# RWKV and FFN kernel on one core: r's mix summed by accumulating DMAs, and the second output of a step moved into the next step

## The chip, the core and the metric

The kernel runs on one core of a Trainium2 chip. The core has TensorE (matrix products, results in PSUM), VectorE, ScalarE and GpSimd, SyncE (SP), which here only issues transfers, and 16 DMA engines that move data between HBM and SBUF, or within SBUF. Every engine works through its own instructions in order; semaphores tie them to each other. The metric is the device time in microseconds (us). The kernel before takes 1563.31 us, the median of 3 runs (1563.0 to 1563.78).

## What is computed

A transformer block with modulated layer norms: an RWKV attention over x of 8 batches, 1024 tokens and 512 channels, then an FFN on the first 2048 tokens. The change is in the attention, which in short is

```python
h = layernorm(x) * (1 + ca) + sa
xx = pad(h, one token earlier)                   # h shifted by a token
xk = h * mix_k + xx * (1 - mix_k)
xv = h * mix_v + xx * (1 - mix_v)
xr = h * mix_r + xx * (1 - mix_r)
k, v = xk @ Wk.T, xv @ Wv.T
sr = sigmoid(xr @ Wr.T)
# over the tokens, with w = -exp(time_decay), u = time_first:
y = (e1 * aa + e2 * vt) / (e1 * bb + e2)         # states aa, bb, pp updated per token
x = x + ga * ((sr * y) @ Wo.T)
```

x is float32. The three mixes xk, xv and xr each need two scaled copies of h (one shifted by a token) and their sum.

## The kernel before

The attention is done in 16 steps of 512 tokens (`STEPS`), two per batch. Data lie transposed, channels on the partitions: `hT` [128, 4, 513] holds h of a step with one column of the step before in front, so that `hT[:, c, 1:513]` is h and `hT[:, c, 0:512]` is h shifted. `mix[m]` (m = 0, 1, 2 for k, v, r; in the profile `whole`) holds a mix in float32. Each mix is split into a leading part `mix_hi` (float32r) and a rest `mix_lo`, and TensorE forms every projection out of three products: hi by hi, lo by hi, hi by lo. Every step has two half passes, u = 2s and 2s + 1, each with 256 of the 512 channels.

In a step the engines do, for step s and the mixes of step s + 1:

- ScalarE: `modulate` (hT of s + 1), `mixprods` for each m (the copy of h scaled by mix, L633), `mix_leading` (L639), the weights of the state scans and of the output (`state_weights` L657 to L665, `output_weight`, L674 and L677), `evacuate_r` (L647, L649), logarithm and inverse of the denominator (L682, L687), and `rstd_of` and `normalise` of step s + 2 (L602, L604, L609).
- VectorE: `add_shifted` (L1317: shifted h times one_less_mix plus the scaled copy), `mix_rest` (L1324), the scans (`running_max` L1344, `denominator_states` L1355, `numerator_states` L1369), `kp` (L1348), products and sums of the states, `output` (L1388: `num` times the inverse, written to `yT`), `residual` (L1398), and the statistics of step s + 2.
- TensorE: the projections (L943 to L945, 24 matmuls of 512 columns for each m and half), the out projection of step s - 1 (L966, two groups of 16), and the transposes of step s + 2 (L923, two groups of 8).
- GpSimd issues accumulating DMAs: `add_states` (L478, 512 KB in SBUF, `num` += state) for each half pass and `add_to_out` (L484, two of 512 KB, into out in HBM). SP loads x, copies x into out and loads the gate rows.

The order on each engine is the order in which the code is written; nothing schedules it. Order and buffers are guarded by counting semaphores. `mixsum_ready` counts VectorE's sums, 12 a step. In the first and the last batch `batch(b, first, last)` is written out, the six in between are a hardware loop over the same code. The last step (15) has no step after it; in batch 7 the FFN's first chunks take the place of the statistics and of `normalise`. `y_first` holds the first FFN chunk and is not used before step 14. The FFN follows from some 860 us on.

Of the kernel before, what the change touches and what calls it, by code (L numbers as in the profile page):

```python
# [53 lines left out]
def network(nc, io, per, scratch, out):  # L54
# [7 lines left out]
    with ExitStack() as ctx:  # L62
# [174 lines left out]
        mixsum_ready = sem("mixsum_ready")  # L237
        mixhi_ready = sem("mixhi_ready")
# [103 lines left out]
        def _(sp):  # L342
# [46 lines left out]
            def batch(b, first, left):  # L389

                for h in range(2):
                    s = b * 2 + h
                    if first and h == 1:
                        sp.wait_ge(gate_rows_ready, 1)
                        sp.dma_start(scratch["gates"].rearrange("g b c -> b g c"), gate_rows).then_inc(gates_stored, 16)
                        sp.wait_ge(gates_stored, 16)
                        load_gate(b)
                    if not first and h == 1:

                        sp.wait_ge(res_ready, b * 8)  # L400
# [12 lines left out]
                    if left == 0 and h == 0:  # L413
                        for half in range(2):
                            sp.wait_ge(out_stored[half], NTOK // ST * 16)
                        load_y(0)
                        residual(s, 0, False)
                        residual(s + 1, 1, False)
# [39 lines left out]
        def _(pool):  # L458
# [20 lines left out]

            def add_to_out(step):  # L480
# [5 lines left out]

            for s in range(STEPS):
                for p in range(2):
                    add_states(s * 2 + p, p, p, s * 2 + p > 0)
                if s > 0:  # L490
                    add_to_out(s - 1)
# [14 lines left out]
        def _(act):  # L506
# [14 lines left out]
            def chunk_modulate(c, ks):  # L521

                p = c // 2
                if c == 0:
                    act.wait_ge(mod2_ready, 2)
                    act.wait_ge(mixsum_ready, STEPS * 12)
# [85 lines left out]
            def modulate(s, b, cs, first_step):  # L612
# [3 lines left out]
                if not first_step:  # L616

                    act.wait_ge(mixsum_ready, s * 12)
# [17 lines left out]
            def mix_leading(s, m):  # L636
                for k in range(0, CT, 2):
                    act.wait_ge(mixsum_ready, s * 12 + 4 * m + k + 2)
                    nc.scalar.activation(mix_hi[:, m, k:k + 2], mix[m][:, k:k + 2], ACT.Copy).then_inc(mixhi_ready, 1)  # L639
# [71 lines left out]
            mixprods(0, 2, range(CT), False)  # L711
            rstd_of(1)
            mix_leading(0, 2)
# [4 lines left out]
            def batch(b, first, last):  # L718
                for h in range(2):
# [25 lines left out]
                    if not last:  # L745
                        rstd_of(s + 2)
                        normalise(s + 2, h)
                    elif h == 0:
                        chunk_rstd(0)
                        chunk_normalise(0)  # L750
                    evacuate_r(u + 1, True)
# [3 lines left out]
                    inverse(u + 1, 1)  # L755
                    if ahead:
                        mixprods(s + 1, 2, range(CT), True)
                        state_weights(u + 2, 0)
                        mix_leading(s + 1, 2)
# [370 lines left out]
        def _(dve):  # L1130
# [164 lines left out]
            def shift(s, h, first_step):  # L1295

                if not first_step:
                    dve.wait_ge(mixsum_ready, s * 12)
# [158 lines left out]
            add_shifted(0, 2, range(CT))  # L1457
# [17 lines left out]
            def batch(b, first, last):  # L1475
                for h in range(2):
# [11 lines left out]
                    denominator(u, 0, 0)  # L1488
                    if ahead:
# [42 lines left out]
                    if ahead:  # L1532
                        add_shifted(s + 1, 2, range(CT))
                    output(u + 1, 1, 1, h, s, not first)
# [164 lines left out]
```

## Time and profile before

| | |
|---|---|
| median of 3 runs | 1563.31 us |
| profiled execution | 1564.54 us, its span 1562.8 us |
| busy, share of the span | TensorE 1498.3 us (96%), VectorE 1320.9 (85%), ScalarE 940.0 (60%), GpSimd 90.7 (6%) |
| L1317, VectorE, all three mixes | 192 instructions, 131.2 us, 746 ns each |
| L633, ScalarE, scaled copies | 192 instructions, 122.4 us, 710 ns each |
| L478, accumulating DMA in SBUF | 32 of 512 KB, 5.2 us from issue to landing (median) |
| L484, accumulating DMA to HBM | 30 of 512 KB, 5.8 us (median) |
| granted TensorE clock, mean | 0.982 of full |

The page cuts the span into 40 slices. In the first 20 or so, the attention, VectorE and TensorE stand at nine tenths and more; behind them, in the FFN, only TensorE does. A busy share says that an engine has little room, not which one the others wait for; that is in the waits and the timeline. Durations in a timeline overlap a little at their ends, so a sequence is measured from start to start.

### The profile page before, as it was taken

The numbers are of one execution on the slowest core, as the hardware profiler recorded it, in microseconds if no ns is written. First come the engines' busy times: TensorE is split into PE (matmuls) and PEld (weight loads), VectorE is DVE, ScalarE is ACT, GpSimd is POOL, SyncE is SP. The second block draws the span as 40 slices with busy tenths as digits, with TensorE's granted clock in tenths as the row PEclk, the third lists the DMA queues.
The fourth block names the chain that finished last, engine by engine and source line by source line (L and its number), as shares of the span: only waits on it lengthen the run. The fifth ranks groups of instructions, "written<-read, shape, count | busy, mean of one in ns | idle before, by whom it ended". The sixth has DMA issues, their size and how long they took to land.

```text
span 1562.8 us, 18649 instructions
## 1 busy us (share of the span) xinstructions
PE 1498.3 (96%) x6189; PEld 1134.5 (73%) x6189; DVE 1320.9 (85%) x1821; ACT 940.0 (60%) x1285; POOL 90.7 (6%) x88
## 2 busy tenths in 40 slices
PE   5799999999999999999999789999999999999997
PEld 3666776677766776667776468888888888888885
DVE  3799999999999999999986977777777777777777
ACT  4788888888888888888876643333333333333331
POOL 0000010100100011000100100000000000000011
PEclk9899999999999999999989989999999999999999
DMA  7013452434524354332645300000000000000044
GB/s 296 28 29 87 95 115 43 93 95 100 109 46 94 87 107 102 52 87 68 155 120 138 52 27 27 27 27 27 27 26 14 27 27 27 27 27 14 27 86 76
DMA packets 60436, 106.98 MB, mean 68 GB/s; under 512 B 5060, under 2 KB 21464, under 8 KB 60144
## 3 DMA queue, kind: packets, MB, share of 16 engines
q0 software_dynamic: 19168, 36.71, 15.8%
q1 hardware_dynamic: 41232, 69.81, 12.9%
q8 instruction: 20, 0.33, 0.1%
q14 instruction: 16, 0.13, 0.0%
HBM read 68.72 MB, written 37.78 MB: 68 GB/s over the span
## 4 chain that ended last, share of the span: by engine, by line
PE 45%; DVE 29%; ACT 13%; issue 10%; DMA 2%; DVEq 1%; SPq 0%; ACTq 0%; POOLq 0%
PE proj L818 6%; PE proj L820 6%; PE proj L819 6%; DVE state L1344 5%; DVE whole L1317 5%; PE proj L888 4%; PE proj L889 4%; PE proj L890 4%; PE misc L890 4%; PE misc L889 4%; PE misc L888 4%; ACT whole L633 3%; ACT state_bufs L660 2%; DVE kp_er L1348 2%; DVE out_weight L1379 2%
## 5 line engine op out<-in xcount | busy, mean ns | idle before, releaser
L943 PE MATMUL proj<-mix_hi,wT_hi 128*128 128x512 f32 x768 | 316.7, 412 | 3.8 <-DVE mix_lo L1324 3.8
L944 PE MATMUL proj<-mix_lo,wT_hi 128*128 128x512 f32 x768 | 302.1, 393 | 0.0
L945 PE MATMUL proj<-mix_hi,wT_lo 128*128 128x512 f32 x768 | 301.9, 393 | 0.0
L580 ACT ACTIVATE hq<-hq 128x512 f32<-128x512 f32 x128 | 80.6, 630 | 282.7 <-DVE hq L1215 147.6
L966 PE MATMUL misc<-wT,yT 128*128 128x512 f32 x512 | 226.8, 596 | 3.3 <-DVE xres L1398 3.3
L966 PEld LDWEIGHTS misc<-wT,yT 128*128 128x128 f32 x512 | 97.0, 191 | 115.7 <-issue 113.2
L818 PE MATMUL proj<-xq_hi,w1q_hi 128*128 128x512 f32 x448 | 175.8, 392 | 3.4 <-DVE xq_lo L1194 1.8
L943 PEld LDWEIGHTS proj<-mix_hi,wT_hi 128*128 128x128 f32 x768 | 146.3, 191 | 41.5 <-DVE mix_lo L1324 8.6
L820 PE MATMUL proj<-xq_hi,w1q_lo 128*128 128x512 f32 x448 | 174.4, 389 | 0.0
L944 PEld LDWEIGHTS proj<-mix_lo,wT_hi 128*128 128x128 f32 x768 | 146.5, 191 | 34.2 <-issue 5.1
L945 PEld LDWEIGHTS proj<-mix_hi,wT_lo 128*128 128x128 f32 x768 | 146.0, 190 | 31.2
L819 PE MATMUL proj<-xq_lo,w1q_hi 128*128 128x512 f32 x384 | 149.4, 389 | 0.0
L1317 DVE SCALAR_TENSOR_TENSOR whole<-hT,one_less_mix,whole 128x512 f32<-128x512 f32 x192 | 131.2, 746 | 3.9 <-ACT whole L633 3.8
L633 ACT ACTIVATE whole<-hT,chan 128x512 f32<-128x512 f32 x192 | 122.4, 710 | 0.0
L1324 DVE TENSOR_TENSOR mix_lo<-whole,mix_hi 128x1024 fp32r<-128x1024 f32 x96 | 113.1, 1220 | 8.8 <-ACT mix_hi L639 8.8
L639 ACT ACTIVATE mix_hi<-whole 128x1024 fp32r<-128x1024 f32 x96 | 97.6, 1048 | 18.1 <-DVE whole L1317 18.0
L1229 DVE TENSOR_TENSOR hq_lo<-hq,hq_hi 128x512 fp32r<-128x512 f32 x128 | 88.4, 691 | 18.1 <-ACT hq_hi L587 17.3
L818 PEld LDWEIGHTS proj<-xq_hi,w1q_hi 128*128 128x128 f32 x448 | 84.1, 188 | 23.5 <-issue 3.4
L820 PEld LDWEIGHTS proj<-xq_hi,w1q_lo 128*128 128x128 f32 x448 | 84.1, 188 | 17.6
L888 PE MATMUL proj<-w_hi,hq_hi 128*128 128x512 f32 x240 | 94.6, 394 | 1.3 <-ACT xq L534 1.1
L574 ACT ACTIVATE hq<-proj 128x512 f32<-128x512 f32 x32 | 19.1, 598 | 126.1 <-PE proj L820 126.1
L890 PE MATMUL proj<-w_hi,hq_lo 128*128 128x512 f32 x240 | 94.1, 392 | 0.0
(181 smaller groups left out, 2767.2 us busy)
## 6 DMA issues: line engine op xcount, KB each, us to landing
xin<-in_x SPq DMA_DIRECT2D x16, 1024.0 KB, 5.2
num<-state POOLq DMA_DIRECT2D x32, 512.0 KB, 5.2
out<-xres POOLq DMA_DIRECT2D x30, 512.0 KB, 5.8
w1q<-in_w SPq DMA_DIRECT2D x32, 256.0 KB, 2.8
w2raw<-in_w SPq DMA_DIRECT2D x16, 512.0 KB, 3.5
y_rest<-out SPq DMA_DIRECT2D x3, 1024.0 KB, 5.6
whole<-in_wmod SPq DMA_DIRECT2D x1, 2048.0 KB, 14.4
gate<-gates SPq DMA_DIRECT2D x8, 256.0 KB, 3.4
```

The lines of the kernel that those rows point to most:

```text
L633: nc.scalar.activation(mix[m][:, c], hT[:, c, 1:ST + 1], ACT.Copy, scale=per["chan"][:, m, c:c + 1]).then_inc(mixprod_ready, 1)
L818: nc.tensor.matmul(up[bank], hi, xq_hi[p][:, slot, k], start=(k == 0), stop=False)
L819: nc.tensor.matmul(up[bank], hi, xq_lo[p][slot][:, k], start=False, stop=False)
L820: last = nc.tensor.matmul(up[bank], lo, xq_hi[p][:, slot, k], start=False, stop=(k == HALF - 1))
L888: nc.tensor.matmul(down[t % 4], hi, whi[:, f], start=(f == 0), stop=False)
L889: nc.tensor.matmul(down[t % 4], hi, wlo[f], start=False, stop=False)
L890: last = nc.tensor.matmul(down[t % 4], lo, whi[:, f], start=False, stop=(f == FT - 1))
L943: nc.tensor.matmul(proj[m][:, i], hi, mix_hi[:, m, c], start=(c == 0), stop=False)
L944: nc.tensor.matmul(proj[m][:, i], hi, mix_lo[:, m, c], start=False, stop=False)
L945: last = nc.tensor.matmul(proj[m][:, i], lo, mix_hi[:, m, c], start=False, stop=(c == CT - 1))
L966: last = nc.tensor.matmul(misc[:, t % 2], yT[:, h, c, t * P:(t + 1) * P], per["wT"][:, MO - SPLIT, c], start=(c == 0), stop=(c == CT - 1))
L1317: nc.vector.scalar_tensor_tensor(out=mix[m][:, c], in0=hT[:, c, 0:ST], scalar=per["one_less_mix"][:, m, c:c + 1], in1=mix[m][:, c], op0=AL ...
```

## The change

For steps 0 to 14 r's mix is no longer summed by VectorE. ScalarE writes both scaled copies, h by mix into `mix[2]` and shifted h by one_less_mix into `y_first`, and GpSimd issues two accumulating DMAs per step, each over two of the four channel tiles (512 KB), that add `y_first` to `mix[2]`. `mix_leading` for m = 2 waits for them. On ScalarE `normalise` moves behind the inverse of the second half pass, and r's leading part ahead of the state weights. On VectorE the second output of a step moves behind `denominator(u, 0, 0)` of the next step. The last step's mix (15) stays as it was. `mixsum_ready` counts 8 a step now, and `shiftprod_ready` and `mix_added` are new.

```diff
+            def add_shifted_products(s):
+                for c in range(0, CT, 2):
+                    pool.wait_ge(mixprod_ready, s * 12 + 8 + c + 2)
+                    pool.wait_ge(shiftprod_ready, s * 4 + c + 2)
+                    pool.dma_start(mix[2][:, c:c + 2], y_first[:, c:c + 2], accum_op=ALU.add).then_inc(mix_added[c // 2], 16)
...
+            add_shifted_products(0)
             for s in range(STEPS):
-                for p in range(2):
-                    add_states(s * 2 + p, p, p, s * 2 + p > 0)
+                add_states(s * 2, 0, 0, s > 0)
+                if s < STEPS - 2:
+                    add_shifted_products(s + 1)
+                add_states(s * 2 + 1, 1, 1, True)
...
+            def shifted_products(s, old):
+
+                if old:
+                    act.wait_ge(in_psum[2], s * 2)
                 for k in range(0, CT, 2):
-                    act.wait_ge(mixsum_ready, s * 12 + 4 * m + k + 2)
+                    if old:
+                        act.wait_ge(mix_added[k // 2], s * 16)
+                    for c in range(k, k + 2):
+                        nc.scalar.activation(mix[2][:, c], hT[:, c, 1:ST + 1], ACT.Copy,
+                                             scale=per["chan"][:, 2, c:c + 1]).then_inc(mixprod_ready, 1)
+                    for c in range(k, k + 2):
+                        nc.scalar.activation(y_first[:, c], hT[:, c, 0:ST], ACT.Copy,
+                                             scale=per["one_less_mix"][:, 2, c:c + 1]).then_inc(shiftprod_ready, 1)
+
+            def mix_leading(s, m, by_dma=False):
+                for k in range(0, CT, 2):
+                    if by_dma:
+                        act.wait_ge(mix_added[k // 2], s * 16 + 16)
+                    else:
+                        act.wait_ge(mixsum_ready, s * 8 + 4 * m + k + 2)
                     nc.scalar.activation(mix_hi[:, m, k:k + 2], mix[m][:, k:k + 2], ACT.Copy).then_inc(mixhi_ready, 1)
...
-            mixprods(0, 2, range(CT), False)
+            act.wait_ge(const_ready, 3)
+            shifted_products(0, False)
             rstd_of(1)
-            mix_leading(0, 2)
+            mix_leading(0, 2, True)
             normalise(1, 1)
...
                     if not last:
                         rstd_of(s + 2)
-                        normalise(s + 2, h)
...
+                    if not last:
+                        shifted_products(s + 1, True)
                     evacuate_r(u + 1, True)
...
                     inverse(u + 1, 1)
+                    if not last:
+                        normalise(s + 2, h)
...
+                        if not last:
+                            mix_leading(s + 1, 2, True)
                         state_weights(u + 2, 0)
-                        mix_leading(s + 1, 2)
+                        if last:
+                            mix_leading(s + 1, 2)
...
                     denominator(u, 0, 0)
+                    if behind:
+                        output(u - 1, 1, 1, 1 - h, s - 1, False)
...
-                    if ahead:
+                    if ahead and last:
                         add_shifted(s + 1, 2, range(CT))
-                    output(u + 1, 1, 1, h, s, not first)
+                    if not ahead:
+                        output(u + 1, 1, 1, h, s, not first)
```

ScalarE, in the loop, from the products of v's mix to the state weights of the next step. Before (xin is the normalised x, kp_er the key part and the receptance, out_weight the denominator):

```order
L633 ACTIVATE whole<-hT,chan 128x512 x4
L601 ISA
L602 ACTIVATE lnv<-mv,eps 128x4
L603 REGISTER_ALU
L604 ACTIVATE rstd<-lnv 128x4
L609 ACTIVATE xin<-xin,nmr,rstd 128x512 x4
L647 ACTIVATE kp_er<-proj,r_floor 128x1024
L649 ACTIVATE kp_er<-kp_er,r_floor 128x1024
```

The same place in the kernel after, from rstd on:

```order
L617 ACTIVATE rstd<-lnv 128x4
L656 REGISTER_ALU
L658 ACTIVATE whole<-hT,chan 128x512 x2
L661 ACTIVATE y_first<-hT,one_less_mix 128x512 x2
L658 ACTIVATE whole<-hT,chan 128x512 x2
L661 ACTIVATE y_first<-hT,one_less_mix 128x512 x2
L678 ACTIVATE kp_er<-proj,r_floor 128x1024
L680 ACTIVATE kp_er<-kp_er,r_floor 128x1024
```

And a little further on there, between the inverse and the state weights:

```order
L713 ACTIVATE out_weight<-out_weight 128x1024
L718 ACTIVATE out_weight<-out_weight,log_shift 128x1024
L622 ACTIVATE xin<-xin,nmr,rstd 128x512 x4
L667 REGISTER_ALU
L670 ACTIVATE mix_hi<-whole 128x1024 x2
L684 REGISTER_ALU
L688 ACTIVATE state_bufs<-kp_er,neg_w 128x512
```

Eight copies stand where `normalise` stood, and `normalise` and r's leading part stand ahead of the state weights, where the four copies of `mixprods` (m = 2) were.

On VectorE the four L1317 and the L1388 behind them leave the place ahead of `mix_rest` of r; the L1388 now stands behind L1374 of the next step, ahead of the four L1317 of k's mix.

GpSimd, the transfers of steps 1 and 2. Before:

```order
L478 DMA num<-state 128x2x512 x4
L484 DMA out<-xres 128x2x512 x2
L478 DMA num<-state 128x2x512 x2
L484 DMA out<-xres 128x2x512 x2
L478 DMA num<-state 128x2x512 x2
```

After:

```order
L482 DMA num<-state 128x2x512
L488 DMA whole<-y_first 128x1024 x2
L482 DMA num<-state 128x2x512
L494 DMA out<-xres 128x2x512 x2
L482 DMA num<-state 128x2x512
L488 DMA whole<-y_first 128x1024 x2
```

Two transfers more stand ahead of the second `num` add of each step: six issues a step instead of four.

## Rows read from the trace of the kernel before

**Rows 1.** Windows, eight passes: start and end, length, busy by engine, clock, DMA, GB/s
```profile
334.10:729.50 395.40, 389.15 (x1537) 277.07 (x1536) 388.02 (x484) 335.19 (x432) 39.06 (x32) 1.00 0.40 85
```

**Rows 2.** Waits, 160 to 820 us: who waited for whom, total, times, longest
```profile
POOL out L484 <- issue: 54.7, 13, 4.8
...
PE misc L923 <- ACT hT L621: 10.1, 13, 0.9
```

**Rows 3.** Timeline of VectorE, one pass: start, length, instructions, idle before
```profile
241.08 2.46 DVE L1355 TENSOR_TENSOR_SCAN state<-state_bufs,state 128x512 f32<-128x512 f32 x2
...
259.57 1.22 DVE L1348 TENSOR_TENSOR kp_er<-proj,state 128x1024 f32<-128x1024 f32 x1
...
261.91 2.73 DVE L1317 SCALAR_TENSOR_TENSOR whole<-hT,one_less_mix,whole 128x512 f32<-128x512 f32 x4
264.55 1.22 DVE L1388 TENSOR_TENSOR yT<-num,out_weight 128x1024 f32<-128x1024 f32 x1
266.27 2.36 DVE L1324 TENSOR_TENSOR mix_lo<-whole,mix_hi 128x1024 fp32r<-128x1024 f32 x2 [0.50 <-ACT mix_hi L639]
...
268.62 2.46 DVE L1355 TENSOR_TENSOR_SCAN state<-state_bufs,state 128x512 f32<-128x512 f32 x2
...
284.49 1.22 DVE L1348 TENSOR_TENSOR kp_er<-proj,state 128x1024 f32<-128x1024 f32 x1
```

**Rows 4.** Timeline of ScalarE, the same pass
```profile
236.48 0.72 ACT L657 ACTIVATE state_bufs<-kp_er,neg_w 128x512 f32<-128x512 f32 x1 [1.65 <-DVE kp_er L1348]
...
243.24 2.55 ACT L633 ACTIVATE whole<-hT,chan 128x512 f32<-128x512 f32 x4
245.70 0.28 ACT L602 ACTIVATE lnv<-mv,eps 128x4 f32<-128x4 f32 x1
...
246.45 2.94 ACT L609 ACTIVATE xin<-xin,nmr,rstd 128x512 f32<-128x512 f32 x4 [0.23 <-DVE nmr L1292]
249.29 1.10 ACT L647 ACTIVATE kp_er<-proj,r_floor 128x1024 f32<-128x1024 f32 x1
...
252.45 1.06 ACT L639 ACTIVATE mix_hi<-whole 128x1024 fp32r<-128x1024 f32 x1 [0.88 <-DVE whole L1317]
...
254.91 1.06 ACT L682 ACTIVATE out_weight<-out_weight 128x1024 f32<-128x1024 f32 x1
...
257.06 2.55 ACT L633 ACTIVATE whole<-hT,chan 128x512 f32<-128x512 f32 x4
```

**Rows 5.** Timeline of TensorE, the same pass
```profile
238.35 7.03 PE L966 MATMUL misc<-wT,yT 128*128 128x512 f32 x16
...
263.01 1.03 PE L923 MATMUL misc<-ident,xin 128*128 128x128 f32 x8
...
270.32 1.32 PE L923 MATMUL misc<-ident,xin 128*128 128x128 f32 x8 [0.82 <-ACT hT L621]
```

**Rows 6.** Timeline of GpSimd, and landings of the seven L478 of 160 to 330 us
```profile
249.49 1.22 POOL L478 DMA_DIRECT2D num<-state  x1 [21.16 <-DVE state L1369]
254.92 1.22 POOL L484 DMA_DIRECT2D out<-xres  x1 [4.21 <-issue]
...
DMA to landing us min/median/max: 5.0/6.4/7.0
```

**Rows 7.** Timeline of SP's queue, the same pass
```profile
271.86 0.38 SPq L359 DMA_DIRECT2D xin<-in_x  x1
```

**Rows 8.** Timeline of ScalarE, start of the program
```profile
48.45 2.55 ACT L633 ACTIVATE whole<-hT,chan 128x512 f32<-128x512 f32 x4
...
56.72 2.00 ACT L639 ACTIVATE mix_hi<-whole 128x1024 fp32r<-128x1024 f32 x2
```

**Rows 9.** Timeline of VectorE, first pass
```profile
109.26 1.20 DVE L1466 TENSOR_SCALAR xres<-misc 8x1024 f32<-8x1024 f32 x1
...
120.14 1.27 DVE L1355 TENSOR_TENSOR_SCAN state<-state_bufs,state 128x512 f32<-128x512 f32 x1
```

More of the change, by code:

```diff
@@ L237, in network @@
         mixsum_ready = sem("mixsum_ready")
+        shiftprod_ready = sem("shiftprod_ready")
+        mix_added = [sem("mix_added0"), sem("mix_added1")]
         mixhi_ready = sem("mixhi_ready")
@@ L415, in batch @@
                             sp.wait_ge(out_stored[half], NTOK // ST * 16)
+                        for half in range(2):
+                            sp.wait_ge(mix_added[half], (STEPS - 1) * 16)
                         load_y(0)
@@ L525, in chunk_modulate @@
                     act.wait_ge(mod2_ready, 2)
-                    act.wait_ge(mixsum_ready, STEPS * 12)
+                    act.wait_ge(mixsum_ready, STEPS * 8 + 4)
                 elif c == 1:
@@ L616, in modulate @@
                 if not first_step:
-                    act.wait_ge(mixsum_ready, s * 12)
+                    act.wait_ge(mixsum_ready, s * 8)
+                    act.wait_ge(shiftprod_ready, s * 4)
                 for c in cs:
@@ L634, in mixprods @@
                                          scale=per["chan"][:, m, c:c + 1]).then_inc(mixprod_ready, 1)
-            def mix_leading(s, m):
+            def shifted_products(s, old):
+                if old:
+                    act.wait_ge(in_psum[2], s * 2)
                 for k in range(0, CT, 2):
-                    act.wait_ge(mixsum_ready, s * 12 + 4 * m + k + 2)
+                    if old:
[12 more added lines that the diff above has]
+                        act.wait_ge(mixsum_ready, s * 8 + 4 * m + k + 2)
                     nc.scalar.activation(mix_hi[:, m, k:k + 2], mix[m][:, k:k + 2], ACT.Copy).then_inc(mixhi_ready, 1)
@@ L755, in batch @@
                     inverse(u + 1, 1)
+                    if not last:
+                        normalise(s + 2, h)
                     if ahead:
-                        mixprods(s + 1, 2, range(CT), True)
+                        if last:
+                            mixprods(s + 1, 2, range(CT), True)
+                        if not last:
+                            mix_leading(s + 1, 2, True)
                         state_weights(u + 2, 0)
-                        mix_leading(s + 1, 2)
+                        if last:
+                            mix_leading(s + 1, 2)
                         output_weight(u + 2, 0, 0, True)
@@ L1297, in shift @@
                 if not first_step:
-                    dve.wait_ge(mixsum_ready, s * 12)
+                    dve.wait_ge(mixsum_ready, s * 8)
+                    dve.wait_ge(shiftprod_ready, s * 4)
                 if h == 0:
@@ L1456, in _ @@
             dve.wait_ge(bn_ready, 8)
-            add_shifted(0, 2, range(CT))
             aggregate()
```

## The prediction, made before the run

> **What bounds the kernel now.** Read the windows first. Between 334.10 and 729.50 us eight passes of the RWKV loop take 395.40 us, 49.43 each; in them VectorE is busy 388.02 and TensorE 389.15, both 98%, ScalarE 335.19, 85%, at full granted clock [rows 1]. Two engines are full, so the waits must tell which is followed. Of 13 passes TensorE stood still 10.1 us, 0.78 a pass, for hT, which ScalarE writes [rows 2]. The transposes after that wait take 1.32 us where the undisturbed group takes 1.03 [rows 5]. TensorE alone would therefore need 49.43 - 0.78 - 0.29 = 48.36 us a pass. VectorE's timeline shows its instructions end to end and one gap of 0.50 in the half pass from 259.57 to 284.49 [rows 3]; I take it that VectorE sets the pace and TensorE follows, through ScalarE. ScalarE has the gaps of an engine that is fed (0.88 before L639 at 252.45) [rows 4]. GpSimd only issues transfers: its `num` add at 249.49 is followed by the next issue at 254.92, with 4.21 us of idle that nothing but the queue itself explains [rows 6]; this happened in 13 passes, 54.7 us [rows 2]. I read it so that the second 512 KB transfer is not issued before the first has landed, 5.43 us after its issue.
>
> So no more than 49.43 - 48.36 = 1.07 us a pass can be won, whatever is taken off VectorE.
>
> **What is removed from VectorE.** The four L1317 products of r's mix, from 261.91 to 264.55, 2.64 us a pass [rows 3]. The L1388 product of the second half, 264.55 up to the next work, is moved behind the states of the next pass; 1.14 us goes from one place of the loop to another (1.22 long, the next instruction overlaps its end). VectorE's own work falls from 49.43 to 46.8 us a pass, below TensorE's 48.36. It is no longer the bound by itself. The moved output is wanted by TensorE's out projection, which in the next pass comes after two projections of 24 matmuls; this group stood at 238.35 [rows 5], a pass later 287.8, and the output now comes before the kp that ends at 285, so TensorE covers the move. In its new place, after 266.8, it also needs its `num` add landed, which below is at 265.
>
> **What is added to ScalarE.** Four scaled copies of the form of L633, four of which take 2.46 us (243.24 to 245.70) [rows 4], and y_first is written where VectorE read hT. ScalarE's work rises from 41.9 to 44.4 us a pass, still below the pass. But these stand in one chain now. From the end of kp (L1348), which frees ScalarE at 236.48, the new order gives, all by starts in [rows 4]: state and output weights 6.76 (236.48 to 243.24); products of v 2.46; rstd 0.52 (245.70 to 246.45 less the 0.23 of waiting); products and shifted products of r, 8 copies, 4.92; the receptance pair 2.28 (249.29 to 252.45 less 0.88); leading part of v 1.90 (a pair of 2.00 in [rows 8], less the 0.1 by which such operations overlap); logarithm and inverse 2.15 (254.91 to 257.06); normalise 2.84 (246.45 to 249.29); leading part of r 1.90; state weights 4.60 until VectorE's first scan starts (236.48 to 241.08, [rows 3, 4]). Sum 30.3 us. ScalarE waits for nothing in it if the adds have landed: kp of the next half pass ends at 260.79 [rows 3] and its state weights start at 236.48 + 25.7 = 262.2, 1.4 later than kp and than the 260.8 of before.
>
> Behind it comes VectorE alone, from that scan to the next kp that ends a pass: 268.62 to 285.76 is 17.14 [rows 3], and the moved output adds 1.14: 18.3. The loop closes: 30.3 + 18.3 = 48.6, against 49.28 for the same pass before (236.48 to 285.76). VectorE's first scan starts at 266.8 instead of 268.62, not at the 264.8 that its own work would allow: 2 us of the relief are lost to ScalarE. **Gain 0.7 us a pass**, 13 passes, 9.1 to 9.5; I take 9.3. TensorE, needing 48.36, still waits a little (0.3).
>
> **The two adds.** The first half's four copies end at 246.2 + 2.5 = 248.8. By the 5.43 of [rows 6] the first add lands at 254.3 and, if the second is queued behind it, that lands at 259.7. ScalarE wants them at 260.3 and 261.3, since normalise was put ahead: 1.5 us of slack, and ScalarE has nothing else queued that could run, since it works in order. The adds of `num` that landed between 160 and 330 took 5.0 to 7.0 us, median 6.4 [rows 6]; the long ones are those beside SP's load and copy from 271.86 on [rows 7], and the stretch of 248.8 to 260 has no transfer of SP. So I take 5.4. On GpSimd the second add stands ahead of `num` of the half pass: that was issued at 249.49 and goes to 259.7, lands at 265; the two `out` adds follow at 265 and 271, the next `num` at 277, landed by 284 even at 7.0, wanted at 287 (the kp at 285 and the two residual parts behind it, 2.3). Six issues of 5.4 to 6 are 34 us of a pass of 48.6: the queue has room, and the chain behind the waiting issues has 3 us of slack. The landings also come later for SP, whose copy of x into out waits for an `out` add; it stood right behind the load at 271.86 and goes to 277, wanted a pass later.
>
> The Trainium skill, "DMA: Bandwidth & Descriptors", section "Anatomy of one DMA", gives 2.0 us plus the bytes at 436 GB/s, an estimate of 3.2 us for 512 KB. The trace disagrees: no add of that size here landed under 5.0. By the page both adds would have landed by 255.3 and the start-up below would cost 2 us less; the sum stays with the rows.
>
> **Start-up.** Here nothing covers the adds. ScalarE's copies start at 48.45 [rows 8]: first half at 50.9, landed at 56.3; second landed at 61.7, its leading part done at 62.7. Before, that pair started at 56.72 and was done at 58.7. So the first kp comes 4.0 us later (if the two adds overlap, the second half being ready at 53.4, 1.2 later). The first pass gives most of it back: VectorE there ran 1 us ahead of where the new ScalarE chain lets it (the pass has no residual product before), so +5.0 at the gate products; from those (109.26) to the scan (120.14) it has 10.88 us of work [rows 9], now less 2.64 and 1.14, 7.1. The scan starts at 121.4, **+1.2**.
>
> **Sum.** +1.2 at the first pass, -9.3 over 13 passes. At the end TensorE goes on from hT, which came 1.7 us after VectorE's scan started (268.62 to 270.32, [rows 3, 5]) and now comes 2.9 after (the scan starts 0.24 after the state weights; output weights 6.76 - 4.36 = 2.4, and 0.7 of the first modulate, taken like one of the four L609 [rows 4]): **+1.2**. From there on (step 15 is mixed in the old way) TensorE runs nearly without waits to the end of this stage and the FFN is untouched. Net -6.9 us; with half the distance to the overlapped adds, -7.3. The profiled execution took 1564.54 (span 1562.8 and 1.74 around), 1.2 above the median 1563.31. The difference is applied to the median: **1556 us**.
>
> **Rivals.**
> (a) The adds overlap and TensorE's own 48.36 is the bound: 13 x 1.07 = 13.9 less 0.8 at start: 1550 to 1553. For: VectorE's and ScalarE's loop is only 0.2 above it. Against: the 4.21 us of idle of the queue.
> (b) An add takes 6.4, the median above: 248.8 + 12.8 = 261.6 against 261.3, and with the hand-over about 0.5 us a pass of ScalarE waiting in the closed chain, 6.5, and 2.0 at start: 1564. No change.
> (c) TensorE's waits are not what I think, and it would need about 49.0 by itself: half of the gain goes, 1560 to 1561.
> (d) **Slower.** The two adds, queued one behind the other, take 7.0 each, the longest of that row: landed at 262.8 plus the issue, ScalarE waits 1.7 us a pass in front of the state weights, VectorE after it, TensorE after both. 13 x 1.7 = 22.1 and 3.2 at start: 1581. It decides from 6.5 us per add on, where the slack and then the gain are used up; every 0.1 us costs 2.6. For: no row shows an add with both sides of 4 KB per partition in one piece. Against: same bytes, quiet stretch.
> (e) It doesn't relieve VectorE, because the freed time is refilled by waiting for ScalarE: that is the 2 us above; if ScalarE's copies at another offset of hT ran longer, 0.1 us each is 0.4 us a pass, 1561.
>
> **How the numbers follow.** Forecast 0.52, with own range 1553 to 1559; (a) 0.16; (b) 0.08; (c) and (e) 0.10; (d) 0.14. What a measurement can tell from no change is 0.2%, 3.1 us, so faster is under 1560.2: forecast, (a) and some of (c): 0.72. Same: 0.11. Slower: (d) and the upper part of (b), 0.17. The range 1549.5 to 1564 leaves out (d) and little of (a).
>
> **What would show it.** In the windows a pass of 48.6 to 48.8, VectorE busy some 46 us, ScalarE 44.4. In the waits: VectorE's first scan (old L1355) waiting for ScalarE's L665 about 2 us a pass, a new line; TensorE's wait for hT down to 0.3; no wait of ScalarE's leading part for a transfer. On GpSimd the second add 5.4 us after the first with idle time put down to issue. In the start a wait of ScalarE of some 5 us for the second add. Wrong would be: ScalarE's leading part of r waiting for a DMA in every pass (d), a pass of 48.4 with TensorE at no wait (a), VectorE waiting for `num`, which would mean that GpSimd's queue has become the chain.

## The result, and the profile after

| | before | after |
|---|---|---|
| median | 1563.15 us (4 runs, 1562.72 to 1563.78) | 1549.41 us (4 runs, 1547.62 to 1550.36) |
| ratio | | 0.9908, interval 0.9896 to 0.992 |
| profiled execution, span | 1564.54, 1562.8 us | 1550.17, 1548.4 us |

The change gains 13.7 us. The forecast was 1556, a gain of 7.3, and the time lies 0.1 under the range. The sign and the place of the gain were as forecast; the forecast had about half of its size.

The windows over the same eight passes, in the columns of [rows 1]:

```profile
328.40:714.98 386.58, 386.57 (x1537) 277.72 (x1536) 366.87 (x453) 350.39 (x464) 52.90 (x48) 1.00 0.51 109
```

A pass takes 48.32 us (before 49.43). VectorE fell from 98% to 95% busy and TensorE, the same 1537 matmuls, stands at 100%. The page's chain that ended last agrees with that at first sight; before it gave TensorE 45%, VectorE 29%, ScalarE 13% and issue 10%:

```profile
PE 89%; DVE 5%; ACT 4%; issue 1%; DMA 1%; SPq 0%; DVEq 0%; ACTq 0%; POOLq 0%
```

The waits of 160 to 820 us (engine and line, whom it waited for, total, times, longest), to be set beside [rows 2]:

```profile
POOL whole L488 <- ACT y_first L661: 283.1, 24, 22.0
...
POOL out L494 <- issue: 122.4, 27, 5.0
...
DVE state L1395 <- ACT state_bufs L696: 26.4, 13, 2.1
...
PEld misc L962 <- ACT hT L635: 2.3, 12, 0.2
```

VectorE's first scan now waits for ScalarE's state weights, 2.0 us a pass: the new line that the prediction named, at the size that it gave. TensorE's wait for hT, 0.78 a pass, is down to 0.2. No wait of ScalarE for an add is left in the passes. In VectorE's timeline (start, length, instruction, idle before) the pass that answers to [rows 3] has one hole:

```profile
256.11 1.23 DVE L1388 TENSOR_TENSOR kp_er<-proj,state 128x1024 f32<-128x1024 f32 x1
257.25 1.28 DVE L1438 TENSOR_TENSOR xres<-misc,gate 128x512 f32<-128x512 f32 x2
258.45 2.35 DVE L1364 TENSOR_TENSOR mix_lo<-whole,mix_hi 128x1024 fp32r<-128x1024 f32 x2
260.72 0.16 DVE L1343 COPY hT<-hT 128x4 f32<-128x4 f32 x1
262.98 2.46 DVE L1395 TENSOR_TENSOR_SCAN state<-state_bufs,state 128x512 f32<-128x512 f32 x2 [2.10 <-ACT state_bufs L696]
```

In ScalarE's timeline the same place shows who is late. It has no hole from the kp that frees it at 233.02 to this scan:

```profile
233.02 0.72 ACT L688 ACTIVATE state_bufs<-kp_er,neg_w 128x512 f32<-128x512 f32 x1 [1.65 <-DVE kp_er L1388]
...
242.66 1.32 ACT L658 ACTIVATE whole<-hT,chan 128x512 f32<-128x512 f32 x2
243.89 1.32 ACT L661 ACTIVATE y_first<-hT,one_less_mix 128x512 f32<-128x512 f32 x2
...
247.58 1.09 ACT L678 ACTIVATE kp_er<-proj,r_floor 128x1024 f32<-128x1024 f32 x1
...
256.61 1.99 ACT L670 ACTIVATE mix_hi<-whole 128x1024 fp32r<-128x1024 f32 x2
258.50 0.71 ACT L688 ACTIVATE state_bufs<-kp_er,neg_w 128x512 f32<-128x512 f32 x1
```

GpSimd's timeline is where the trace contradicts the prediction. Both adds go out, 2.54 us apart; only the transfers behind them have the idle time that [rows 6] showed:

```profile
245.80 0.91 POOL L488 DMA_DIRECT2D whole<-y_first  x1 [22.01 <-ACT y_first L661]
248.34 0.87 POOL L488 DMA_DIRECT2D whole<-y_first  x1 [1.63 <-ACT y_first L661]
250.56 1.20 POOL L482 DMA_DIRECT2D num<-state  x1 [1.35 <-issue]
256.14 1.22 POOL L494 DMA_DIRECT2D out<-xres  x1 [4.38 <-issue]
262.14 1.20 POOL L494 DMA_DIRECT2D out<-xres  x1 [4.77 <-issue]
```

The second add waited for ScalarE's copies and not for the first add. The page's list of DMA issues has the size and the median time from issue to landing:

```profile
num<-state POOLq DMA_DIRECT2D x32, 512.0 KB, 5.4
whole<-y_first POOLq DMA_DIRECT2D x30, 512.0 KB, 4.6
```

**Where the 14.4 us of span went.** The starts of kp mark the program's progress. Before, the first, the fourth, the thirtieth and the last of them:

```profile
62.87 1.23 DVE L1348 TENSOR_TENSOR kp_er<-proj,state 128x1024 f32<-128x1024 f32 x1
...
136.24 1.22 DVE L1348 TENSOR_TENSOR kp_er<-proj,state 128x1024 f32<-128x1024 f32 x1
...
777.77 1.22 DVE L1348 TENSOR_TENSOR kp_er<-proj,state 128x1024 f32<-128x1024 f32 x1
...
837.53 1.22 DVE L1348 TENSOR_TENSOR kp_er<-proj,state 128x1024 f32<-128x1024 f32 x1
```

And after:

```profile
63.59 1.22 DVE L1388 TENSOR_TENSOR kp_er<-proj,state 128x1024 f32<-128x1024 f32 x1
...
135.10 1.22 DVE L1388 TENSOR_TENSOR kp_er<-proj,state 128x1024 f32<-128x1024 f32 x1
...
762.32 1.22 DVE L1388 TENSOR_TENSOR kp_er<-proj,state 128x1024 f32<-128x1024 f32 x1
...
823.40 1.23 DVE L1388 TENSOR_TENSOR kp_er<-proj,state 128x1024 f32<-128x1024 f32 x1
```

| stretch | forecast | measured |
|---|---|---|
| up to the first kp | +4.0 | +0.7 |
| from there to the fourth kp (first pass) | -2.8 | -1.9 |
| 13 passes | -9.3 | -14.3 |
| last pass | +1.2 | +1.3 |
| FFN | 0 | -0.3 |
| sum | -6.9 | -14.4 |

### The profile page after: what moved, and what is told of

Its sections match the earlier page's. It is cut to its first block, busy times and chain, and to the rows that moved or that the text cites. A ratio compares the mean times of both kernels' runs of the same rounds, so it can differ in the third digit from the quotient of the medians.

```text
span 1548.4 us, 18688 instructions
## 1 busy us (share of the span) xinstructions
PE 1494.2 (96%) x6189; PEld 1136.6 (73%) x6189; DVE 1281.5 (83%) x1761; ACT 969.0 (63%) x1345; POOL 116.6 (8%) x118
## 4 chain that ended last, share of the span: by engine, by line
PE 89%; DVE 5%; ACT 4%; issue 1%; DMA 1%; SPq 0%; DVEq 0%; ACTq 0%; POOLq 0%
PE misc L1005 13%; PE proj L982 10%; PE proj L983 10%; PE proj L984 10%; PE proj L857 6%; PE proj L859 6%; PE proj L858 6%; PE proj L927 4%; PE proj L929 4%; PE proj L928 4%; PE misc L929 4%; PE misc L928 4%; PE misc L927 4%; PE misc L962 2%; DMA whole<-in_wmod 1%
## 5 line engine op out<-in xcount | busy, mean ns | idle before, releaser
L1395 DVE TENSOR_TENSOR_SCAN state<-state_bufs,state 128x512 f32<-128x512 f32 x64 | 78.7, 1271 | 33.2 <-ACT state_bufs L696 32.7
L929 PE MATMUL misc<-w_hi,hq_lo 128*128 128x512 f32 x240 | 93.4, 389 | 0.0
```

The source lines that it names most:

```text
L929: last = nc.tensor.matmul(down[t % 4], lo, whi[:, f], start=False, stop=(f == FT - 1))
```

## The experiments

In what follows a pass is measured from one second-half kp to the next, between 250 and 730 us; two kinds alternate, and the mean is given. Theory A: the adds are hidden, and what ends the pass after is TensorE or, as close, the loop over ScalarE and VectorE; relief of VectorE paid because ScalarE's order was changed with it.

### What ends the pass after

**TensorE lighter.**

```diff
-                                nc.tensor.matmul(proj[m][:, i], hi, mix_lo[:, m, c], start=False, stop=False)
+                                if m != MR:
+                                    nc.tensor.matmul(proj[m][:, i], hi, mix_lo[:, m, c], start=False, stop=False)
```

> The kernel after, in which TensorE leaves out the second of the three products of r (rest by leading part), 16 matmuls of 0.227 us, 3.6 us a pass less. Theory A (TensorE the bound, the loop of ScalarE and VectorE 0.1 us behind it): the passes go from 48.3 to 48.24 or little less, 1 to 2 us in 13 passes, plus the stretches at both ends where only TensorE is followed, up to 3.6 for each of some 3 steps: 1537 to 1547, and VectorE's waits for ScalarE stay at 2.1. If TensorE were the bound by a wide margin: 13 x 3.6 = 47 us less, 1502.

Measured 1552.9 (ratio 0.993, 0.9916 to 0.9943). The pass is 48.32, as in the kernel after, though TensorE has 16 matmuls less in it. The windows of the steady passes and of the pass behind them, in the columns of [rows 1]:

```profile
250.00:730.00 480.00, 457.36 (x1757) 318.61 (x1756) 455.38 (x561) 435.84 (x578) 65.22 (x59) 0.98 0.51 109
730.00:820.00 90.00, 85.75 (x336) 62.02 (x336) 71.75 (x87) 62.19 (x79) 10.54 (x9) 0.87 0.57 142
```

TensorE now has 22.6 us of idle in 480 and nothing got shorter. So in the kernel after TensorE isn't the bound, though its busy share says 100% and the chain 89%. VectorE's wait of 2.0 us a pass for ScalarE is still there. The expectation was wrong: this is the loop that the prediction had named. The time even rose: in the stretch behind the passes the granted clock is 0.87 (0.92 in the kernel after), the last pass is 62.8 long where it was 61.1, and the last kp comes at 825.25, 1.9 late. The thirtieth kp still comes at the same time (762.40 against 762.32), so this is all in the last pass, in which TensorE stands still for 4.2 us.

**The output back at its old place.**

```diff
-                    if behind:
-                        output(u - 1, 1, 1, 1 - h, s - 1, False)
...
-                    if not ahead:
-                        output(u + 1, 1, 1, h, s, not first)
+                    output(u + 1, 1, 1, h, s, not first)
```

> The kernel after, with the second output of a step put back to its old place on VectorE, behind the residual and ahead of the rest of r's mix. Theory A: TensorE alone now sets the pace, 48.3 us a pass, and the loop of ScalarE and VectorE (48.24 in the trace after) runs just under it; VectorE idles 2.1 us a pass ahead of the scan, so the output is free there: 1549, within 1.5. Theory B (that of the prediction): the loop of ScalarE and VectorE sets the pace; the output leaves it, 1.14 us a pass less, 13 passes, 1535. Theory C: the output needed its new place because its num add lands later; it would wait there, over 1 us a pass, 1560 or more.

Measured 1545.7 (0.9892, 0.9877 to 0.9907), pass 48.19: theory A had the bound right, its time was 2 us too high at the least. The moved output stands behind the scan, in the closed loop; put back it fills the hole. VectorE's timeline of this run:

```profile
256.13 1.22 DVE L1428 TENSOR_TENSOR yT<-num,out_weight 128x1024 f32<-128x1024 f32 x1
257.26 2.35 DVE L1364 TENSOR_TENSOR mix_lo<-whole,mix_hi 128x1024 fp32r<-128x1024 f32 x2
...
260.66 2.46 DVE L1395 TENSOR_TENSOR_SCAN state<-state_bufs,state 128x512 f32<-128x512 f32 x2 [0.97 <-ACT state_bufs L696]
```

The hole shrinks from 2.10 to 0.97. The loop is 1.14 shorter, but the pass only 0.13: now TensorE is the bound. ScalarE's waits for it in 250 to 730 us:

```profile
ACT kp_er L678 <- PE proj L984: 20.0, 10, 2.0
...
ACT hT L635 <- PE misc L962: 11.8, 10, 1.2
```

The first of them is as long in the kernel after (21.2 in 10); the second, 1.2 us a pass, is new (there 1.5 us in all). The next run shows the bound itself.

**Both.** The two edits above together.

> Both: the output at its old place and TensorE without the second product of r. Theory A: the loop of ScalarE and VectorE is now the only bound and is 1.14 shorter, 47.1 us a pass: 13 x 1.1 = 14 us below the run with the light product alone, 1523 to 1533. Rival: the loop is closed elsewhere (through the receptance or num), and the run is as the light one, 1537 to 1547.

Measured 1534.76 (0.9818, 0.9805 to 0.9831), pass 47.18. With TensorE out of the way the loop shows its own length: 48.32 - 1.14 = 47.18, to the hundredth. The total is 2 us above the range expected; the last pass is long again, 61.2, at a granted clock of 0.89. The four passes together:

| pass, us | TensorE whole | TensorE lighter |
|---|---|---|
| output moved | 48.32 (after) | 48.32 |
| output back | 48.19 | 47.18 |

Each entry is the longer of the loop (48.32 or 47.18) and TensorE (48.19 whole). In the kernel after the two are 0.13 apart, which is why a page cannot tell them.

**Is the variant really better?** The same kernel and the kernel after, in one series.

> The kernel after with the output of the second half at its old place, timed again beside the kernel after in more rounds. Theory A (in the kernel after the loop over ScalarE and VectorE, 48.3, and TensorE, 48.2, are both within 0.1 of the pass; the moved output costs 1.1 us in the loop and pays nothing, so without the move TensorE alone sets the pass): 1545 to 1548, 2 to 4 us below the kernel after. Rival: the first measurement's 3.7 us were the spread between programs, and the two are equal within 1 us.

> The kernel after, unchanged, timed in the same rounds as the variant with the output at its old place: 1549.4 plus or minus 1.5, as it was.

Measured 1545.43 (0.9881, 0.9864 to 0.9897; runs 1544.33 to 1546.63) and 1548.06 (0.9897, 0.9881 to 0.9914; runs 1546.92 to 1549.19): 2.6 us better, and in this series no run of the one reaches a run of the other (the variant's slowest run of the series before, 1547.85, does). In the profiled executions the 13 passes take 625.6 against 627.3 us, 0.13 less each. The last pass is 1.7 shorter (59.4 against 61.1), but that goes with the granted clock, 0.91 against 0.89, and not with the order: the same kernel had a last pass of 58.05 at 0.94 in the series before. So the order itself is shown to be worth the 1.7 us of the passes. This is the best whole version of the study.

### Why before stood at 49.43

**Relief alone.** The kernel before; VectorE makes r's sum over 8 of its 512 columns.

```diff
-                    nc.vector.scalar_tensor_tensor(out=mix[m][:, c], in0=hT[:, c, 0:ST],
+                    n = 8 if m == 2 else ST
+                    nc.vector.scalar_tensor_tensor(out=mix[m][:, c, 0:n], in0=hT[:, c, 0:n],
```

> The kernel before, in which VectorE adds the shifted copy of r's mix only over 8 of 512 columns: the sum is left out, with no copies on ScalarE and no DMA in its place. Theory A: VectorE was the bound at 49.43, TensorE alone needs 48.3; a pass goes to 48.3 and the run to 1548 to 1550, so the copies and adds of the change cost nothing. Rival: ScalarE's extra 2.5 us and the adds cost part of the relief, which this run then gets back: under 1545.

Measured 1559.86 (0.9975, 0.9963 to 0.9986), pass 49.42 against 49.43. The expectation was wrong, and mine of [rows 3] with it: VectorE, 98% busy, loses most of 2.64 us of work a pass and the pass stays. Its timeline:

```profile
257.73 1.22 DVE L1389 TENSOR_TENSOR yT<-num,out_weight 128x1024 f32<-128x1024 f32 x1
261.55 2.36 DVE L1325 TENSOR_TENSOR mix_lo<-whole,mix_hi 128x1024 fp32r<-128x1024 f32 x2 [2.60 <-ACT mix_hi L639]
...
263.90 2.45 DVE L1356 TENSOR_TENSOR_SCAN state<-state_bufs,state 128x512 f32<-128x512 f32 x2
```

All of the freed time is a longer wait, 2.60 instead of the 0.50 of [rows 3]. In the old order ScalarE makes, behind kp, first the state weights (4.4 us) and then r's leading part, and VectorE makes r's rest (2.35) before it starts the scan: some 7.8 us from the end of kp to the scan (4.4, then 1.1 for the first half of the leading part, behind which VectorE can start, then 2.35), whatever VectorE has to do meanwhile. That gap of half a microsecond was the bound. The 3.8 us of the total stand outside the steady passes: the second-half kp at 724.7 comes 4.8 us before the 729.5 of before, and that lead is there from the first kp on (58.6 against 62.9); the last pass gives 1.8 of it back (61.6 against 59.8), at a granted clock of 0.89 against 0.91.

**The move of the output alone**, in the kernel before (the edit of the output of the change, nothing else).

> The kernel before with only the second output of a step moved into the next step. Theory A: VectorE is the bound and works through the same instructions, 49.43 a pass, no change: 1563, within 1.5; it may pay where VectorE waited 0.5 us for r's leading part, which is now asked for 1.1 earlier, up to 0.5 us a pass more, 1569. Rival: the moved output is what frees the loop (kp of the next half pass, ScalarE's state weights): 1555.

Measured 1578.06 (1.0089, 1.0075 to 1.0102), pass 50.56. Neither expectation reaches it (1563 to 1569, or 1555). VectorE's timeline:

```profile
262.12 2.73 DVE L1317 SCALAR_TENSOR_TENSOR whole<-hT,one_less_mix,whole 128x512 f32<-128x512 f32 x4
266.49 2.36 DVE L1324 TENSOR_TENSOR mix_lo<-whole,mix_hi 128x1024 fp32r<-128x1024 f32 x2 [1.64 <-ACT mix_hi L639]
```

The 1.14 us of the output are gone from the stretch that ScalarE's chain covers (the wait grows from 0.50 to 1.64, by 1.14) and stand in the stretch behind the scan, which nothing covers (the pass grows by 1.13). Work taken from a covered place and put on the loop costs its whole length.

**The leading part of r back** behind the state weights, in the kernel after.

```diff
-                        if not last:
-                            mix_leading(s + 1, 2, True)
                         state_weights(u + 2, 0)
-                        if last:
-                            mix_leading(s + 1, 2)
+                        mix_leading(s + 1, 2, not last)
```

> The kernel after, with r's leading part behind the state weights again, as before; normalise stays behind the inverse. It splits the loss of the run in which both were put back (1617, a pass of 53.4). By the after trace the state weights would run from 257.5 to 261.9, r's leading part to 263.8, the first rest to 264.1 and the second to 265.2, and VectorE's first scan would start at 265.2 instead of 262.98: 2.2 us more a pass, 50.5, about 1578. Rival: the whole loss of that run came from the leading part, 1617, and the place of normalise costs nothing.

Measured 1577.37 (1.0083, 1.0067 to 1.01), pass 50.56, as expected. VectorE's timeline:

```profile
266.88 2.36 DVE L1361 TENSOR_TENSOR mix_lo<-whole,mix_hi 128x1024 fp32r<-128x1024 f32 x2 [4.28 <-ACT mix_hi L670]
```

The wait is 0.50 + 2.64 (the sum) + 1.14 (the output) = 4.28, and the pass is that of the run before this one. With this one piece of order put back the adds gain nothing at all, and the output's move costs what it costs alone. Moving r's leading part is worth 50.56 - 48.32 = 2.24 a pass.

**Leading part and normalise back.** As above, and `normalise` behind `rstd_of` again.

```diff
                         rstd_of(s + 2)
+                        normalise(s + 2, h)
...
-                    if not last:
-                        normalise(s + 2, h)
```

> The kernel after, with ScalarE's old order of two operations: normalise right behind rstd, and r's leading part behind the state weights. Theory A: the receptance comes 2.8 us later on ScalarE, VectorE waits for it by some 2.4 ahead of the full denominator, kp and the state weights move with it, and the loop of ScalarE and VectorE grows from 48.24 to about 49.6, above TensorE's 48.3: 1.3 us a pass, 17 in all, 1566. Rival: TensorE has slack enough on all its inputs and the order on ScalarE is indifferent, 1549.

Measured 1617.24 (1.0342, 1.0328 to 1.0356), pass 53.40, far beyond what was expected. The waits of 250 to 730 us show a second place, beside that of the leading part:

```profile
DVE mix_lo L1360 <- ACT mix_hi L670: 38.5, 9, 4.3
...
DVE out_weight L1415 <- ACT kp_er L680: 24.8, 9, 2.8
```

The receptance pair stands behind the eight copies and `normalise`, and VectorE needs it for the denominator that comes ahead of kp. 53.40 - 50.56 is 2.84, the length of `normalise` [rows 4]. So its move was not a nicety: with four copies more on ScalarE, `normalise` had to leave the place ahead of the receptance.

**Order alone.** The kernel before with the new order of ScalarE, and VectorE's sum right behind that of v.

```diff
                         rstd_of(s + 2)
-                        normalise(s + 2, h)
+                        mixprods(s + 1, 2, range(CT), True)
...
+                    if not last:
+                        normalise(s + 2, h)
+                        mix_leading(s + 1, 2)
                     if ahead:
-                        mixprods(s + 1, 2, range(CT), True)
                         state_weights(u + 2, 0)
-                        mix_leading(s + 1, 2)
...
+                    if not last:
+                        add_shifted(s + 1, 2, range(CT))
                     full_denominator(u + 1, 1)
...
-                    if ahead:
+                    if ahead and last:
                         add_shifted(s + 1, 2, range(CT))
```

(For the last step the old order stays in each place.)

> The kernel before, with the order of the kernel after but not its relief: up to step 14 ScalarE's four scaled copies of r's mix stand behind rstd, normalise behind the inverse, and r's leading part ahead of the state weights; VectorE still makes r's sum (four instructions, 2.64 us), now right behind v's sum, ahead of kp; the output of the second half stays where it was. No accumulating DMAs for r. Theory A (order and relief are both needed: relief alone gave nothing, since ScalarE's leading part stood behind the state weights; order alone gives nothing, since VectorE's own work of 49.3 us fills the pass): a pass of 49.3 to 49.9, 1562 to 1568. Rival R (the order alone is what pays): a pass of 48.3, 1549.

Measured 1568.26 (1.0035, 1.0024 to 1.0047), pass 49.82, at the upper end of what theory A expected (the time 0.3 above it). So neither half pays by itself:

| pass, us | VectorE makes r's sum | it does not |
|---|---|---|
| old order | 49.43 (before) | 49.42 |
| new order | 49.82 | 48.32 (after) |

(The kernel after has the moved output and the four further copies on ScalarE besides; with the output back it is 48.19.) The sum has to stand somewhere on VectorE, and ahead of kp it is in front of what ScalarE waits for. Only this place was tried.

### The two adds

**Two pieces of 2 KB per partition.** The adds pair the channel tiles 0 and 2, and 1 and 3, so that each moves the same 512 KB in twice the pieces, as the `num` adds do.

```diff
+                    pair = slice(c // 2, CT, 2)
...
-                    pool.dma_start(mix[2][:, c:c + 2], y_first[:, c:c + 2], accum_op=ALU.add).then_inc(mix_added[c // 2], 16)
+                    pool.dma_start(mix[2][:, pair], y_first[:, pair], accum_op=ALU.add).then_inc(mix_added[c // 2], 16)
```

(The copies, r's leading part and its rest take the tiles in the same pairs.)

> The kernel after, with r's tiles paired 0 and 2, 1 and 3 instead of 0 and 1, 2 and 3: the same bytes in each add, but two pieces of 2 KB per partition instead of one of 4 KB, as num and xres have them. Theory A: what lets the second add go out at once is its number of pieces (128 instead of 256); with 256 it waits for the first to land, as in the forecast: idle of 2.5 us and more on GpSimd ahead of the second add, the second landed at 10.6 to 10.9 after the first's issue, where ScalarE wants it 11.7 after; no wait in the passes, 2 to 3 us more at the start: 1551 to 1553. Rival: the pieces do not matter and the queue had room for other reasons: 1549.4, second add issued 2.5 after the first.

Measured 1574.88 (1.0069, 1.0055 to 1.0083). GpSimd's timeline of this run, at the start and in a pass:

```profile
50.82 1.35 POOL L489 DMA_DIRECT2D whole<-y_first  x1 [49.34 <-ACT whole L659]
56.01 1.23 POOL L489 DMA_DIRECT2D whole<-y_first  x1 [3.85 <-issue]
...
350.09 1.21 POOL L489 DMA_DIRECT2D whole<-y_first  x1 [20.97 <-ACT whole L659]
355.26 1.21 POOL L489 DMA_DIRECT2D whole<-y_first  x1 [3.95 <-issue]
...
380.94 1.23 POOL L482 DMA_DIRECT2D num<-state  x1 [7.91 <-issue]
```

With 2 KB pieces the second add does stand behind the first, 5.2 us, as I had forecast of the real ones. The first kp comes at 65.9, against 63.6 after. I had also said that the queue has room in the passes, and that was wrong: the last `num` add of a pass goes out at 380.94 after 7.9 us of idle that only the issue explains, where in the kernel after it waits for its states, and VectorE waits for it:

```profile
DVE yT L1432 <- DMA num<-state: 12.0, 5, 2.8
```

The two kinds of pass are then 48.2 and between 49.7 and 50.8 (52.3 for the one just ahead of 250 us). Six issues one behind the other were thus a risk of the order of rival (d), by another gate than the one it named.

**One add of 1 MB per step.**

```diff
-                for c in range(0, CT, 2):
-                    pool.wait_ge(mixprod_ready, s * 12 + 8 + c + 2)
-                    pool.wait_ge(shiftprod_ready, s * 4 + c + 2)
-                    pool.dma_start(mix[2][:, c:c + 2], y_first[:, c:c + 2], accum_op=ALU.add).then_inc(mix_added[c // 2], 16)
+                pool.wait_ge(mixprod_ready, s * 12 + 12)
+                pool.wait_ge(shiftprod_ready, s * 4 + 4)
+                pool.dma_start(mix[2], y_first[:], accum_op=ALU.add).then_inc(mix_added[0], 16)
```

> The kernel after, with one add of 1 MB per step instead of two of 512 KB. It goes out when all eight copies are done, 2.5 us later than the first now, and takes by the engine time of the 512 KB adds (4.6 to landing, of which some 1.5 is fixed) 7.5 to 8 us. ScalarE wants it 8.3 us after that issue. Theory A: it just fits, 1549 to 1552, at the start 1 to 2 more. Rival: it lands at 9 or more and ScalarE waits 1 us in every pass in the chain that closes the loop of ScalarE and VectorE, 1560.

Measured 1553.89 (0.9931, 0.9917 to 0.9944), between the two that were expected. ScalarE doesn't wait for it in the passes, which are 48.31 but for two of 49.5 and 49.8, in which VectorE waits for `num` (3.7 us in two times). The first kp comes at 66.9, 3.3 later than after: at the start nothing covers the add, and ScalarE waits 6.9 us for it, where it waits 3.6 for the two.

## Why the prediction was half right

**The loop** (ScalarE from kp to the scan, VectorE from the scan to kp) was the right mechanism and the wrong size. I had 30.3 + 18.3 = 48.6. Measured in the trace after: 262.98 - 233.02 = 29.96 and 281.26 - 262.98 = 18.28, together 48.24. The VectorE term was right to 0.02. ScalarE's was 0.34 too long: the receptance pair took 2.18 (2.28), rstd 0.43 (0.52), the state weights up to the scan 4.48 (4.60), and some hundredths in others. My terms were distances between starts in a stretch in which ScalarE was fed and paused between some of them; without the pauses they close up.

**The gain of a pass** was the difference of two nearly equal lengths, so 0.36 in the loop was half of it. Besides, I set 48.6 against 49.28, one kind of pass, and multiplied by 13, where the other kind is 49.58 before and 48.41 after: by the means, 49.43 and 48.32, the gain is 1.11, so my 0.7 lacks 0.4: 0.36 by the loop and the rest by the choice of the pass. By 13 passes that is 5.0 of the 7.5 us that were missing.

**The adds.** The step "if the second is queued behind it" failed. [rows 6] showed a `num` add of two pieces per partition, and behind it 4.2 us of idle; I carried it over to an add of one piece per partition. The trace after has the second add 2.54 us behind the first, and each lands 4.6 us after its issue (I took 5.4). The run with 2 KB pieces shows that the row was read rightly for what it was. At the start this is 3.3 us (+0.7 instead of +4.0). The first pass gives back 1.9 instead of 2.8, which fits that less is left to give back, but was not traced; net the start is 2.3 better than forecast. The Trainium skill, "DMA: Bandwidth & Descriptors", section "Anatomy of one DMA", would give 3.2 us by its estimate; the measured 4.6 lies between that and my 5.4. My remark that the start would then cost 2 us less doesn't follow from my working: with 3.2 an add the second lands at 50.9 + 6.4 = 57.3 instead of 61.7, 4.4 earlier.

**What bounds the kernel.** I wrote that VectorE sets the pace before. That failed: taking its r sum away moves the pass by 0.01. The 0.50 us gap of [rows 3], which I read as a small loss, was the closing link of the chain through ScalarE. The sum didn't suffer from it, since it was made from the new loop and not from VectorE's relief; but what turns the relief into a gain is the new place of r's leading part: 2.24 a pass, less 1.14 for the moved output, is the 1.11 measured within 0.01.

**TensorE's own 48.36** was a good bound, 0.17 too high: measured 48.19 with the output back. Rival (a) named this and overlapping adds, and its 1550 to 1553 came nearest to the time. Of its two parts the adds were right; TensorE is not the bound of the kernel after, by 0.13 us. The sign that I had named for (a), a pass of 48.4 with TensorE at no wait, is there all the same: it can't tell the two bounds apart.

**The last pass**: +1.2 forecast, +1.3 measured, and that agreement was luck. I had let TensorE go on later, from a later hT. The windows of the last pass, before and after, in the columns of [rows 1], don't show that:

```profile
777.77:837.53 59.76, 59.56 (x254) 45.23 (x253) 46.28 (x57) 36.80 (x48) 4.88 (x4) 0.91 0.50 122
762.32:823.40 61.08, 61.08 (x254) 46.99 (x253) 46.38 (x58) 36.90 (x48) 4.84 (x4) 0.89 0.48 119
```

TensorE has the same 254 matmuls and no gap in the kernel after. What differs is the clock that it is granted: it falls to half, 1.2 GHz, while TensorE is busy without a break with 64 matmuls of 8 columns (`misc<-siluT,xin`), and stays there for 10.2 us before and for 13.7 after. The same 64, before and after:

```profile
807.23 9.62 PE L999 MATMUL misc<-siluT,xin 128*128 128x8 f32 x64
791.47 11.09 PE L1038 MATMUL misc<-siluT,xin 128*128 128x8 f32 x64
```

At half clock half of the time is lost, 5.1 and 6.8 us; without it the pass before would take about 54.6 and the one after 54.3: not longer at all. With the same kernel and the output at its old place the stretch was 6.8 us in one profiled execution and 10.2 in the other, and the pass 58.05 and 59.40. So the length of the last pass in one profile says nothing of the order of the instructions. What decides the length of that stretch is open.

**Signs named ahead.** VectorE's wait of about 2 us for the state weights, TensorE's for hT down, no wait for a transfer in the passes: all there. "The second add 5.4 us after the first" and "a wait of 5 us for it at the start": not there; the waits at the start are 2.04 and 1.54:

```profile
55.96 1.06 ACT L670 ACTIVATE mix_hi<-whole 128x1024 fp32r<-128x1024 f32 x1 [2.04 <-DMA whole<-y_first]
58.56 1.06 ACT L670 ACTIVATE mix_hi<-whole 128x1024 fp32r<-128x1024 f32 x1 [1.54 <-DMA whole<-y_first]
```

Of rival (e), the copies at the other offset of hT: they take 1.32 for two, at either offset, so nothing of it.

## What to carry to other kernels

A small gap on the engine that looks full can be the closing link of a loop: ask of it what would happen to the gap if the work ahead of it were halved. Here the gap would have taken all of the relief; what paid was to put the instruction that the gap waited for ahead of the weights. And where two lengths nearly agree, the busy share and the chain name either; lighten one engine and see whether the pass moves.

## What had not been expected of the hardware

- Accumulating adds of 512 KB within SBUF from GpSimd's queue: with one 4 KB piece per partition two go out 2.54 us apart and land 4.6 us after issue (median of 30); with two 2 KB pieces per partition the next goes out 5.2 us later, with 3.9 of idle that only the issue explains, and they land in 4.8. The instruction itself takes 0.9 against 1.2 us.
- How many transfers go out together can be worked out from these rows, counting pieces as 128 partitions by the pieces of each. The `num` add (256) goes out 0.64 us behind the 1 MB add of one 8 KB piece per partition (128), and in the kernel after it goes out at 250.56, when the first of r's two adds has landed (245.80 + 4.6 = 250.4) and the second hasn't: 384 pieces not landed, with its own. Whatever would bring them to 512 waits until a transfer has landed. This is an estimate from the timelines of three kernels: the one after, the one with 2 KB pieces and the one with a single add. The limit itself was not measured.
- A lighter TensorE can cost time: with 16 matmuls less a pass its granted clock fell to 0.98 in the passes and 0.87 in the stretch behind them (1.00 and 0.92 with them), and the whole kernel took 3.5 us more (another series) at passes of the same length. In the last pass TensorE stood still for 4.2 us and went on at half clock for some 5 us; that the clock is the cause was not isolated.
- In the one stretch with 64 matmuls of 8 columns the granted clock fell to half in all ten profiles looked at, for 6.8, 10.2 or 13.7 us, and for 6.8 and 10.2 in two executions of the same kernel, with last passes of 58.05 and 59.40.
